# A second accumulating DMA per tile, later folds, and the first filter piece read ahead of the gathers

### Which function is being tuned?

```python
e = stack([tbl_f[ids[:, f]] for f in range(32)], axis=1)       # 1024 x 32 fields x 32 dims
prev, outs = e, []
for W in (filter_0, filter_1):                                  # 1024 -> 128 units, 4096 -> 128 units
    z = einsum('bhd,bmd->bhmd', e, prev).reshape(b, h * m, d)
    prev = relu(einsum('bpd,pn->bnd', z, W[0]))
    outs.append(prev)
z = sum(concatenate(outs, axis=1), axis=-1)                     # 1024 x 256
h = concatenate([z, dense_ctx], axis=1)
h = maximum(h @ W_top1 + b_top1, 0)
h = maximum(h @ W_top2 + b_top2, 0)
y = h @ W_top3
```

### What does the change do?

In the tiles before the last three a second accumulating DMA adds slot 1 onto slot 0, one iteration behind the first one; GpSimd then folds slot 0 itself, after one addition (slot 0 and slot 4, into `part`) in the tiles with five products and none in those with four. This happens two iterations behind the tile, and VectorE adds the tile up after four tiles instead of three. ScalarE's release of a product buffer is now the first fold of the tile four before. At the beginning the first piece of the filter is read right behind the ids, and its two blocks are rounded and subtracted ahead of everything else; the second piece follows the first half of the gathers. The transposes that keep TensorE at work are 40 and then 6 behind the gathers, and the leads of slab 1's work and of the layer 2 sums move by some steps. In the tail GpSimd makes one of the last tile's additions, and VectorE folds both tile 31 and tile 30.

```diff
--- before.py
+++ after.py
@@ -59,6 +59,7 @@
 ALL_TILES = SLABS * TILES
 LAST_TILE = ALL_TILES - 1
 BY_DMA = ALL_TILES - 2
+BY_TWO = BY_DMA - 1
 HALF_SLOTS = 2
 
 
@@ -88,6 +89,8 @@
 def additions(tile):
 
     products = len(a_steps(tile))
+    if tile < BY_TWO:
+        return products - 2 * HALF_SLOTS
     return products - HALF_SLOTS - 1 if tile < BY_DMA else products - 1
 
 
@@ -105,8 +108,8 @@
 }
 
 EARLY_LEAD = {
-    1: LEAD | {"x0": [28], "multiply": [28, 27, 26, 25, 24], "copy": [26, 24, 22, 20, 18],
-               "transpose": [24, 22, 20, 18, 16], "layer 1": [14, 13, 12, 11, 10], "finish": [7], "low": [6],
+    1: LEAD | {"x0": [27], "multiply": [27, 25, 23, 21, 19], "copy": [24, 22, 20, 18, 16],
+               "transpose": [22, 20, 18, 17, 15], "layer 1": [13, 12, 11, 10, 9], "finish": [7], "low": [6],
                "sum": [-17], "pairs": [], "last high": [], "last low": []},
     EARLY: LEAD | {"pairs": [42, 39, 36, 33, 29], "last high": [27], "last low": [25],
                    "multiply": [], "copy": [], "transpose": []},
@@ -114,9 +117,9 @@
 }
 LATER_LEAD = LEAD | {"multiply": [], "copy": [], "transpose": []}
 FIRST_SUM_AT = 9
-SUM2_AT, FIRST_SUM2_AT = 26, 10
-ADD_AT, ADD_LAG = 3, 3
-WARM_UP = 38
+SUM2_AT, FIRST_SUM2_AT = 30, 14
+ADD_AT, ADD_LAG = 3, 4
+WARM_UP = [40, 6]
 MLP_AFTER = 5
 HALVES = 2
 HALF_COLS = COLS // HALVES
@@ -126,7 +129,7 @@
 HALF_DIM = DIM // HALF_TILES
 GROUPS = HALVES + SLABS - 1
 VECTOR_COPIES = [1, 3]
-W1_HIGH = [0, 2, 6]
+W1_HIGH = [2, 4, 6]
 W1_HIGH_AT = {0: 6, 2: 7}
 W1_LOW = [2, 4, 6]
 W1_LOW_AT = {1: [6, 7]}
@@ -353,6 +356,7 @@
         prods_done = sem("prods_done")
         macs_done = sem("macs_done")
         slots_added = [sem(f"slots_added{i}") for i in range(2)]
+        slot_added = [sem(f"slot_added{i}") for i in range(2)]
         sums_done = sem("sums_done")
         folds_done = sem("folds_done")
         last_added = sem("last_added")
@@ -470,13 +474,13 @@
                                      fields(n, first, [row, LAST_FIELDS], two)).then_inc(last_loaded[n], 16)
 
             sp.dma_start(ids_sb[:], ids_t).then_inc(ids_loaded, 16)
-            sp.wait_ge(ids_loaded, 16)
+            read_w1(0)
             sp.dma_start(folds[:], folds_in).then_inc(fold_loaded, 16)
             sp.dma_start(tails[:], tails_in).then_inc(fold_loaded, 16)
             sp.wait_ge(gathered_half[0], 16 * HALF_GATHERS)
-            read_w1(0)
+            read_w1(1)
             sp.wait_ge(gathered_half[1], 16 * HALF_GATHERS)
-            for i in range(1, W1_PIECES):
+            for i in range(2, W1_PIECES):
                 read_w1(i)
             sp.dma_start(last_folds[:], last_folds_in).then_inc(last_fold_loaded, 16)
             sp.dma_start(small[:], small_in).then_inc(small_loaded, 16)
@@ -526,8 +530,9 @@
 
                 if i == 0:
                     wait(pool, folds_done, 2 * tile)
-                    pool.wait_ge(sums_done, sums_before(tile + 1))
-                    nc.gpsimd.tensor_tensor(folded[:], part[:, tile % 2, 0:2 * UNITS], part[:, tile % 2, 2 * UNITS:],
+                    wait(pool, sums_done, sums_before(tile + 1))
+                    whole = part[:, tile % 2, :] if additions(tile) > 0 else prod[:, tile % PROD_TILES, 0, :]
+                    nc.gpsimd.tensor_tensor(folded[:], whole[:, 0:2 * UNITS], whole[:, 2 * UNITS:],
                                             ALU.add).then_inc(folds_done, 1)
                 else:
                     pool.wait_ge(folds_done, 2 * tile + 1)
@@ -543,6 +548,23 @@
                 pool.wait_ge(macs_done, macs_before(tile + 1))
                 nc.gpsimd.dma_start(slots[:, 0:half], slots[:, half:], accum_op=ALU.add
                                     ).then_inc(slots_added[tile % 2], 16)
+
+            def add_slot(tile):
+
+                pool.wait_ge(slots_added[tile % 2], 16 * (tile // 2 + 1))
+                nc.gpsimd.dma_start(prod[:, tile % PROD_TILES, 0, :], prod[:, tile % PROD_TILES, 1, :], accum_op=ALU.add
+                                    ).then_inc(slot_added[tile % 2], 16)
+
+            def finish_sum(tile):
+
+                pool.wait_ge(slot_added[tile % 2], 16 * (tile // 2 + 1))
+                if additions(tile) > 0:
+                    wait(pool, folds_done, 2 * (tile - 2) + 1)
+                    pool.wait_ge(prods_done, prods_before(tile) + 2 * HALF_SLOTS + 1)
+                    nc.gpsimd.tensor_tensor(part[:, tile % 2, :], prod[:, tile % PROD_TILES, 0, :],
+                                            prod[:, tile % PROD_TILES, 2 * HALF_SLOTS, :], ALU.add).then_inc(sums_done, 1)
+                for i in range(2):
+                    fold(tile, i)
 
             def add_rest(tile):
 
@@ -560,11 +582,15 @@
 
             def add_up_last():
 
+                finish_sum(BY_TWO - 1)
                 add_rest(BY_DMA - 1)
-                for i in range(additions(BY_DMA)):
+                add_product(BY_DMA, 0)
+                pool.wait_ge(folds_done, 2 * (LAST_TILE - 2) + 1)
+                pool.wait_ge(prods_done, prods_before(LAST_TILE) + 3)
+                mine = [prod[:, LAST_TILE % PROD_TILES, a, :] for a in range(1, 3)]
+                nc.gpsimd.tensor_tensor(part[:, LAST_TILE % 2, :], mine[0], mine[1], ALU.add).then_inc(last_added, 1)
+                for i in range(1, additions(BY_DMA)):
                     add_product(BY_DMA, i)
-                for i in range(2):
-                    fold(BY_DMA, i)
 
             nc.gpsimd.memset(ident[:], 0.0).then_inc(ident_steps, 1)
             pool.wait_ge(ident_steps, 1)
@@ -593,7 +619,9 @@
             for tile in range(BY_DMA):
                 add_slots(tile)
                 if tile > 0:
-                    add_rest(tile - 1)
+                    add_slot(tile - 1)
+                if tile > 1:
+                    finish_sum(tile - 2)
                 for g in range(gathers_before(tile), gathers_before(tile + 1)):
                     gather(g)
             add_up_last()
@@ -616,9 +644,8 @@
                 i = a_steps(tile).index(k)
                 if s == a_steps(tile)[0] and n >= EARLY:
                     act.wait_ge(x0_ready, n - EARLY + 1)
-                if i == 0:
-                    before = tile - PROD_TILES
-                    wait(act, sums_done, sums_before(before + 1))
+                if i == 0 and tile >= PROD_TILES:
+                    act.wait_ge(folds_done, 2 * (tile - PROD_TILES) + 1)
                 act.wait_ge(mix_done, n * STEPS + s + 1)
                 for u in range(GROUP):
                     cols = slice(u * UNITS, (u + 1) * UNITS)
@@ -815,7 +842,10 @@
                     cur2_tile = layer1_ps[:, 0:UNITS]
                     so_far = to
                 else:
-                    dve.wait_ge(folds_done, 2 * (tile + 1))
+                    if tile == BY_DMA:
+                        dve.wait_ge(last_folded, 4)
+                    else:
+                        dve.wait_ge(folds_done, 2 * (tile + 1))
                     cur2_tile = cur2[:, tile % 2, :]
                 if first:
                     wait(dve, sum2_done, group)
@@ -824,23 +854,28 @@
                     dve.wait_ge(acc2_added, tile)
                     nc.vector.scalar_tensor_tensor(to, cur2_tile, 0.0, so_far, ALU.max, ALU.add).then_inc(acc2_added, 1)
 
-            def fold_last():
-
-                added = part[:, LAST_TILE % 2, :]
-                mine = [prod[:, LAST_TILE % PROD_TILES, a, :] for a in range(len(a_steps(LAST_TILE)))]
-                dve.wait_ge(folds_done, 2 * (LAST_TILE - 2) + 1)
-                dve.wait_ge(prods_done, prods_before(ALL_TILES))
-                for i, more in enumerate(mine[2:]):
-                    if i > 0:
-                        dve.wait_ge(last_added, i)
-                    nc.vector.tensor_tensor(added, mine[1] if i == 0 else added, more, ALU.add).then_inc(last_added, 1)
-                dve.wait_ge(last_added, len(mine) - 2)
-                dve.wait_ge(folds_done, 2 * LAST_TILE)
+            def fold_down(tile, so_far):
+
+                added = part[:, tile % 2, :]
+                wait(dve, last_folded, so_far)
                 nc.vector.tensor_tensor(folded[:], added[:, 0:2 * UNITS], added[:, 2 * UNITS:],
                                         ALU.add).then_inc(last_folded, 1)
-                dve.wait_ge(last_folded, 1)
-                nc.vector.tensor_tensor(cur2[:, LAST_TILE % 2, :], folded[:, 0:UNITS], folded[:, UNITS:],
+                dve.wait_ge(last_folded, so_far + 1)
+                nc.vector.tensor_tensor(cur2[:, tile % 2, :], folded[:, 0:UNITS], folded[:, UNITS:],
                                         ALU.add).then_inc(last_folded, 1)
+
+            def fold_last():
+
+                added = part[:, LAST_TILE % 2, :]
+                last = len(a_steps(LAST_TILE)) - 1
+                dve.wait_ge(prods_done, prods_before(ALL_TILES))
+                dve.wait_ge(last_added, 1)
```

(40 more changed lines are left out.)

### What did one profiled run look like?

The page is one execution under the profiler, slowest core; times in us unless marked ns, Lnnn a source line. Parts: engine busy times, 40 slices in busy tenths (PEclk is TensorE's granted clock), DMA queues, the critical chain, the costliest instruction groups (busy, mean ns, idle before and its releaser), DMA issues.

```text
span 246.2 us, 3851 instructions; the slowest of 8 cores (242.5 to 246.2 us)
## 1 busy us (share of the span) xinstructions
PE 234.7 (95%) x1002; PEld 181.1 (74%) x1002; DVE 190.0 (77%) x588; ACT 176.3 (72%) x611; POOL 166.6 (68%) x178
## 2 busy tenths in 40 slices
PE   7896799999997999999999999999999999999976
PEld 7774575777785777877788678877887788888865
DVE  0776974799589996989696979899877658789930
ACT  2259694696699568995899669966997689886511
POOL 5645429488986989588969883857666755777800
PEclk9999999999999999999999999999999999999967
DMA  3384169279677354996596467964444443544000
GB/s 87 100 206 114 19 113 245 76 145 262 154 172 217 75 107 91 187 288 180 109 238 149 91 116 147 235 149 85 88 85 87 85 85 75 100 85 87 3 0 0
DMA packets 13672, 30.36 MB, mean 123 GB/s; under 512 B 2273, under 2 KB 4354, under 8 KB 13650
## 3 DMA queue, kind: packets, MB, share of 16 engines
q0 software_dynamic: 5344, 16.26, 35.7%
q1 hardware_dynamic: 8306, 13.86, 20.2%
HBM read 13.59 MB, written 0.79 MB: 58 GB/s over the span
## 4 chain that ended last, share of the span: by engine, by line
PE 79%; DVE 8%; issue 6%; DMA 3%; ACT 2%; SPq 0%
PE mix L980 22%; PE mix L981 21%; PE mix L982 21%; PE layer_ps L959 8%; DVE prod L802 4%; DMA prod<-in_w 2%; PE layer_ps L951 2%; PE mix L1022 1%; DVE w_lo L703 1%; ACT prod L626 1%; PE mix L1060 1%; DVE pairs L751 1%; PE layer_ps L931 1%; DVE part L836 1%; DMA ids_sb<-in_ids_t 1%
## 5 line engine op out<-in xcount | busy, mean ns | idle before, releaser
L626 ACT ACTIVATE prod<-mix,x 128x128 f32<-128x128 f32 x420 | 116.5, 387 | 31.1 <-PE mix L982 29.6
L980 PE MATMUL mix<-w_hi,cur_hi 128*128 128x512 f32 x256 | 113.1, 442 | 3.4 <-DVE prod L802 1.4
L802 DVE SCALAR_TENSOR_TENSOR prod<-mix,x,prod 128x128 f32<-128x128 f32 x348 | 95.2, 342 | 23.5 <-ACT prod L626 17.6
L982 PE MATMUL mix<-w_hi,cur_lo 128*128 128x512 f32 x256 | 100.2, 391 | 0.0
L981 PE MATMUL mix<-w_lo,cur_hi 128*128 128x512 f32 x256 | 100.2, 391 | 0.0
L980 PEld LDWEIGHTS mix<-w_hi,cur_hi 128*128 128x128 f32 x256 | 48.1, 188 | 21.9 <-issue 7.9
L981 PEld LDWEIGHTS mix<-w_lo,cur_hi 128*128 128x128 f32 x256 | 48.2, 188 | 15.2 <-issue 6.7
L982 PEld LDWEIGHTS mix<-w_hi,cur_lo 128*128 128x128 f32 x256 | 48.0, 188 | 10.5
L544 POOL DMA_DIRECT2D prod<-prod x30 | 28.1, 936 | 39.3 <-DVE prod L802 33.1
L553 POOL TENSOR_TENSOR part<-prod 128x512 f32<-128x512 f32 x30 | 48.1, 1603 | 3.7 <-DMA prod<-prod 3.7
L626 ACT ACTIVATE prod<-mix,x_twice 128x128 f32<-128x128 f32 x144 | 40.0, 400 | 9.7 <-PE mix L982 9.2
(11 more groups left out here) (81 smaller groups left out, 133.6 us busy)
## 6 DMA issues: line engine op xcount, KB each, us to landing
prod<-prod POOLq DMA_DIRECT2D x30, 512.0 KB
window<-fields_scratch SPq DMA_DIRECT2D x24, 256.0 KB, 5.3
prod<-in_w SPq DMA_DIRECT2D x4, 512.0 KB, 7.0
base<-fields_scratch SPq DMA_DIRECT2D x6, 256.0 KB, 3.5
top<-in_top SPq DMA_DIRECT2D x2, 512.0 KB, 7.7
fields_scratch<-land SPq DMA_DIRECT2D x12, 64.0 KB
base_last<-fields_scratch SPq DMA_DIRECT2D x9, 64.0 KB, 3.3
window_last<-fields_scratch SPq DMA_DIRECT2D x9, 64.0 KB, 3.0
```

What stands on the lines that cost most here:

```text
L626: op = nc.scalar.activation(prod[:, tile % PROD_TILES, i, cols], mix[(n * STEPS + s) % MIX_BANKS][:, cols], ACT.Copy, scale=scale_of(n, j, h))
L802: nc.vector.scalar_tensor_tensor(so_far, mix[(n * STEPS + s) % MIX_BANKS][:, cols], scale_of(n, j, h), so_far, ALU.mult, ALU.add).then_inc ...
L980: nc.tensor.matmul(bank[:], hi, w1_hi[:, cols], start=True, stop=False)
L982: nc.tensor.matmul(bank[:], lo, w1_hi[:, cols], start=False, stop=True).then_inc(mix_done, 1)
```

### How fast was the old version?

| what | value |
|---|---|
| median of three runs | 247.55 us |
| the profiled execution's own time | 247.98 us |
| its span on the slowest core | 246.2 us |
| TensorE matmul busy | 234.7 us, 95% |
| VectorE busy | 190.0 us, 77% |
| ScalarE busy | 176.3 us, 72% |
| GpSimd busy | 166.6 us, 68% |
| DMA of GpSimd's queue | 16.26 MB, 35.7% of 16 engines |
| DMA of SyncE's queue | 13.86 MB, 20.2% of 16 engines |
| accumulating DMA, 512 KB each | 30 |
| chain that ended last | PE 79%, DVE 8%, issue 6%, DMA 3%, ACT 2% |

### What happened to the run time?

New time over old: 1.0498, so slower.

The changed kernel takes 260.12 us (median of six runs) against 248.04 us for the kernel before in the same rounds: ratio 1.0498, 95% interval 1.0462 to 1.0534, so 5% slower. The range of the forecast ended at 248.0.

A forecast was written before the change was run, and what follows sets the result against it. The prediction took TensorE to bound the kernel from about 24 to 231 us. Its terms summed as 247.55 - 2.0 (beginning) + 0.2 (shared DMA engines) - 0.3 (tail), middle 0, to 245.4 us, range 243.3 to 248.0 us.

The forecast's parts named there:

- The beginning: Up to the start of layer 1's multiplies: two TensorE gaps close and multiplies start earlier, 2.0 us gained less 0.2.
- Both gaps of TensorE: At the beginning, TensorE's stands of 1.33 us before L980 and 0.57 us soon after should close.
- The 0.2 us for shared DMA engines: At the beginning, a loss of 0.2 us because the gathers share the DMA engines with 1 MB.
- The middle: TensorE-bound tiles: later folds free ScalarE's buffer in some 2.9 us, against about 4 us until needed; counted 0.
- one DMA issue of 0.88 us replaces one addition: Middle, per tile: GpSimd swaps an addition of 1.29 us or more for a 0.88 us issue, winning nothing directly.
- The tail: After the last product: one VectorE addition of 0.84 us leaves the chain, a late tile adds 0.25; net 0.3 us gained.
- The strongest way to the other side: Middle: second DMA lands late, ScalarE's buffer is taken; 0.15 us in 28 tiles, 4.2 us, gives 249.6; slower side 0.13.

### Why was the prediction wrong?

The forecast was 245.4 us with a range to 248.0; the kernel takes 260.1. **The main cause is the order of folds, additions and sums that the second DMA brought with it, above all the place of TensorE's sum over a slab's tiles.** A slab is 32 steps. VectorE adds a tile up four tiles behind instead of three, so the slab's last addition stands at step 27, and TensorE, which works in order, has the sum at step 30. Before, the distance was seven steps; now it is three, and VectorE is late for it each time. TensorE stands up to 1.9 us at a sum, on the slowest core 7.4 us in nine waits, 6.3 us of them in the eight ahead of the tail, where the kernel before had none. Four kernels show what it costs:

- Without the second DMA but with the same late order the kernel still takes 259.3 us.
- With the sums put six steps behind the addition as well it takes 251.4 us.
- With folds, additions and sums all back in their place of before, and only the new beginning and the new division of the tail's work kept, it takes 245.7 us.
- In the kernel before, the sums moved up to three steps cost 3.4 us by themselves.

So the order holds 13.6 us between otherwise like kernels, and the distance of the sums alone 7.9 of them. With the second DMA in place the same distance costs less, 3.7 us (260.1 against 256.4 us): with the sums six steps behind, VectorE waits longer for its window loads, the 256 KB of embedding rows that it multiplies for layer 1 (18.6 us against 7.7 us on the slowest cores).

- *The beginning, with the filter read ahead of the gathers, gains 2.0 us less 0.2.* Right. Both gaps of TensorE, 1.33 and 0.57 us, closed, and the beginning alone makes the kernel before 2.1 us faster (245.9 against 248.0 us). The 0.2 us for shared DMA engines was not taken apart.
- *The middle counts as 0, since TensorE is bound and ScalarE's buffer comes free in time.* This step failed. That TensorE is busy without a gap means that nothing off it is gained; it means as well that every new wait on it is lost in full. Only one consumer of the folds was counted, ScalarE's buffer release. The diff also moved VectorE's addition by a tile and the sums from step 26 to 30, and a subtraction shows it: 26 - 19 = 7 steps before, 30 - 27 = 3 after. The buffer release that was counted did cost ScalarE 3.3 to 7.1 us of waiting on a core, but it is not the main cause: without the second DMA that wait was 1.7 to 2.2 us and the kernel still took 259.3 us, and in no trace does TensorE wait for one of ScalarE's products. Whether a part of it reached TensorE through VectorE was not taken apart.
- *On GpSimd one DMA issue of 0.88 us replaces one addition, for no gain.* The issue took 1.16 us on the mean, and the exchange does more on both sides. The addition on GpSimd had slowed VectorE's products of windows: they took 1,097 ns on the mean before and 749 ns in the changed kernel, 24 times. Against that stand 7.6 MB more through the DMA engines. Taking the second DMA out gains 0.8 us with the sums three steps behind and 5.0 us with the sums six steps behind; that it is so by these two sides is a reading, not tested.
- *The tail, from the last layer 2 matmul on, gains 0.3 us.* This step failed too. It lost 3.4 us (median of the cores, 13.7 to 17.1 us), since the forecast took GpSimd to be ready. With folds a tile later GpSimd still has tiles 28, 29 and 30 before it, and waited 2.13 us for tile 28's second DMA; VectorE waited 1.38 us for GpSimd's addition, and its own then took 1.67 us beside GpSimd's next one, not the 0.84 us of before. With the folds one iteration behind, and the same division of the work, the tail takes 13.5 us, 0.2 less than before. That is near the forecast's 0.3, but in part by luck: the one addition that VectorE had left took 1.51 us there, against 1.17 and 0.84 us for the two of before. Of the 3.4 us some 2 are the order itself: on the three cores where the tail's mean granted clock was 0.76 to 0.78 before, it took 15.1 to 15.2 us, and four cores of the changed kernel took 17.1 us at 0.80. The rest goes with a lower clock, by medians 0.80 instead of 0.85, behind stands of TensorE of 2.46 and 1.08 us for VectorE on the slowest core, where they were 0.95 and 0.38 us before.
- *The strongest way to the other side: the second DMA lands late and ScalarE finds its buffer taken, 249.6 us.* The side was right and the route was the lesser one. That its 4.2 us is near the 5.0 us that the second DMA costs once the sums are late is luck: by the waits that cost goes by way of VectorE's window loads (3.9 to 8.6 us on the cores of the changed kernel, 18.6 us on the slowest with late sums), more than by ScalarE's buffers (9.2 us there). The way that mattered most was not named at all.

Around slab 2 a stand cost more than its length. Two stretches of the slowest core of the changed kernel, columns: stretch and length, busy time of PE, PEld, DVE, ACT and POOL, granted clock, DMA share, GB/s.

```profile
73.00:77.00 4.00, 1.67 (x7) 0.76 (x6) 3.84 (x14) 2.69 (x10) 2.48 (x3) 1.00 1.00 276
77.00:81.00 4.00, 4.00 (x12) 3.22 (x13) 1.13 (x4) 1.14 (x4) 2.54 (x5) 0.58 0.87 160
```

TensorE was idle for 2.3 of four microseconds, 1.89 of them before the sum, and then ran at a granted clock of 0.58, mostly the lower level of 1.2 GHz, with a matmul of 512 columns every 0.43 us instead of 0.23. The clock fell there on five of the eight cores, and they took 31.2 to 33.6 us from slab 2 to slab 3; the three others had the stand of 1.89 us too, kept a granted clock of 1.00 and took 29.8 to 31.0 us. The Trainium skill (TensorE: Matmul & The Clock Gate, Back-to-back issue gap) gives the spacing of isolated matmuls as the columns divided by 1.2, or divided by 2.4 with 2.5 added, in ns, an estimate of 0.43 and 0.22 us here; the trace agrees, with 0.43 and 0.23. For a stream with weight loads, which this is, the same section has some 131 ns at 512 columns, and there the measured 0.23 us decides.

What stays open: the 3.2 us of the tail and the 1.2 us around slab 2 by which the kernel with late sums and without the second DMA exceeds the one before went together, with folds, additions and sums put back in their place, and were not taken apart further.

### What carries over to other kernels?

When a stage of a pipelined kernel is put one tile later, list every consumer of its result on every engine and recount the steps between producer and consumer; a bound engine that waits in order turns each missing step into lost time, even for a matmul of 0.3 us. Read the waits of the bound engine first, since busier neighbours may be harmless and idler ones no gain. Take two suspects out singly and together: here the second DMA cost 0.8 or 5.0 us by whether the sums were close or late.

### What was not expected of the hardware?

The same product of windows on VectorE, both inputs in SBUF, takes 0.68 us with GpSimd idle and 2.45 us beside GpSimd's additions (timelines of VectorE and GpSimd, kernel before):

```profile
73.81 0.68 DVE L751 TENSOR_TENSOR pairs<-window,base 128x512 f32<-128x512 f32 x1
76.48 2.45 DVE L751 TENSOR_TENSOR pairs<-window,base 128x512 f32<-128x512 f32 x1
```

```profile
76.74 1.63 POOL L553 TENSOR_TENSOR part<-prod 128x512 f32<-128x512 f32 x1
```

In the changed kernel the same instruction of slab 1 falls beside the DMA issues:

```profile
74.93 0.68 DVE L778 TENSOR_TENSOR pairs<-window,base 128x512 f32<-128x512 f32 x1
```

The Trainium skill (SBUF — State Buffer, Who interferes with whom) says that a VectorE instruction with two SBUF inputs contends with a GpSimd instruction that reads SBUF, because its second input comes through the read port that the two share, and that the shared pair of ports is an exclusive lock. The trace agrees: the product, which had started 0.26 us before the addition, ended 0.56 us after it and took 1.77 us longer. Over all 24 products the mean was 1,097 ns before (slowest core) and 749 ns in the changed kernel:

```profile
L751 DVE TENSOR_TENSOR pairs<-window,base 128x512 f32<-128x512 f32 x24 | 26.3, 1097 | 0.9 <-DMA window<-fields_scratch 0.9
```

An accumulating DMA in place of such an addition frees VectorE, and costs DMA time: from 80 to 180 us GpSimd's queue held 63.5% of the DMA engines on the slowest core against 43.3% before. A window of 256 KB landed there 7.3 us after its issue instead of 5.3 us, but that is the largest difference: over the eight cores the medians were 5.8 to 7.3 us against 5.3 to 6.1 us before.
